# One decoder layer: a quarter of the scan's input blocks by a matmul with B on a diagonal, and one product in 32 on VectorE

**Profile.** One profiled execution on the slowest core, in us unless ns is written; L12 is line 12 of the kernel. 1 busy time (PEld: TensorE's weight loads), 2 busy tenths in 40 slices (PEclk: granted clock), 3 DMA queues, 4 the chain that ended last, 5 costly groups with the idle time before them and its releaser, 6 DMA issues. The chain is left out here.

```text
span 1894.2 us, 31499 instructions
## 1 busy us (share of the span) xinstructions
PE 1546.6 (82%) x10500; PEld 1284.1 (68%) x10500; DVE 1585.4 (84%) x1544; ACT 1455.4 (77%) x2642; POOL 1363.4 (72%) x618
## 2 busy tenths in 40 slices
PE   7977777777778888777888877888887899998897
PEld 3434777777677777766777776777776776777584
DVE  6676999999999999989999999999998425553357
ACT  3657999999999999989999998999996023332242
POOL 0044999999899999979999997999998002220633
PEclk9977999999999999989999998999999979997999
DMA  3003333333323333323333342332333236000464
GB/s 119 9 6 108 109 111 111 106 105 112 122 91 112 108 106 109 134 78 106 108 111 111 111 134 79 110 107 107 111 112 122 90 109 212 0 0 1 149 196 134
DMA packets 84818, 192.88 MB, mean 102 GB/s; under 512 B 9091, under 2 KB 46175, under 8 KB 84719
## 3 DMA queue, kind: packets, MB, share of 16 engines
q1 hardware_dynamic: 81647, 183.13, 28.7%
q0 software_dynamic: 3072, 8.39, 1.5%
HBM read 165.90 MB, written 25.59 MB: 101 GB/s over the span
## 5 line engine op out<-in xcount | busy, mean ns | idle before, releaser
L889 POOL TENSOR_TENSOR prod<-x,C_all 128x1024 f32<-128x1024 f32 x512 | 1219.7, 2398 | 71.7 <-DVE x L804 54.8
L804 DVE TENSOR_TENSOR_SCAN x<-decay,inp 128x1024 f32<-128x1024 f32 x512 | 1149.3, 2270 | 15.0 <-ACT decay L692 5.3
L709 PE MATMUL inp<-ident,inT 128*128 128x128 f32 x4096 | 558.8, 280 | 259.6 <-DVE x L804 133.9
L686 ACT ACTIVATE inT<-duT,B_now 128x256 f32<-128x256 f32 x1792 | 741.5, 500 | 16.4 <-PE inp L709 16.4
L709 PEld LDWEIGHTS inp<-ident,inT 128*128 128x128 f32 x4096 | 451.4, 143 | 353.4 <-ACT inT L686 154.5
L692 ACT ACTIVATE decay<-delta,rates_now 128x1024 f32<-128x1024 f32 x512 | 559.5, 1143 | 11.0 <-DVE x L804 11.0
L717 PE MATMUL yT<-ident,prod 128*128 128x128 f32 x4096 | 538.4, 275 | 2.5 <-POOL prod L889 2.5
L717 PEld LDWEIGHTS yT<-ident,prod 128*128 128x128 f32 x4096 | 470.6, 143 | 5.7 <-POOL prod L889 3.4
L1061 POOL TENSOR_TENSOR p<-p,den 128x1232 f32<-128x1232 f32 x16 | 36.0, 2249 | 119.4 <-DVE den L1025 119.4
L797 DVE TENSOR_SCALAR inT<-duT,B_now 128x256 f32<-128x256 f32 x256 | 116.8, 457 | 0.2 <-PE inp L709 0.2
L489 POOL TENSOR_TENSOR delta<-pos,delta 128x1024 f32<-128x1024 f32 x8 | 18.8, 2354 | 126.4 <-DVE delta L557 126.4
(11 more groups left out here) (182 smaller groups left out, 1174.4 us busy)
## 6 DMA issues: line engine op xcount, KB each, us to landing
C_all<-C_dram SPq DMA_DIRECT2D x256, 512.0 KB, 3.7
xs_dram<-zero SPq DMA_DIRECT2D x2, 2944.0 KB, 17.7
eo_dram<-eo SPq DMA_DIRECT2D x46, 128.0 KB, 2.7
xs<-xs_dram SPq DMA_DIRECT2D x22, 256.0 KB, 3.0
sz_dram<-sz SPq DMA_DIRECT2D x8, 512.0 KB, 2.6
sz_q<-sz_dram SPq DMA_DIRECT2D x4, 1024.0 KB, 6.3
vo_dram<-vo SPq DMA_DIRECT2D x2, 1232.0 KB
vo_in<-vo_dram SPq DMA_DIRECT2D x2, 1152.0 KB
```

The costliest lines, as they stand in the source:

```text
L686: last = nc.scalar.activation(inT[n % N_T][:, c, :], chunks(quarter)[:, c, :], ACT.Identity, scale=B_now[s][:, c, col:col + 1])
L709: last = nc.tensor.transpose(inp[i % N_IN][:, c * P:(c + 1) * P], inT[n % N_T][:, c, k * P:(k + 1) * P], mem["ident"][:])
L804: nc.vector.tensor_tensor_scan(state[i % N_STATE][:], decay[i % N_DECAY][:], inp[i % N_IN][:], 0.0, ALU.mult, ALU.add).then_inc(scan_done, 1)
L889: nc.gpsimd.tensor_tensor(prod[i % N_PROD][:], state[i % N_STATE][:], C_all[n % N_C][:], ALU.mult).then_inc(prod_done, 1)
```

**Timings so far.**

- median of three executions: 1902.89 us
- the profiled execution, its own time: 1896.02 us
- its span: 1894.2 us
- granted TensorE clock, mean: 0.955
- PE busy: 1546.6 us (82%)
- DVE busy: 1585.4 us (84%)
- ACT busy: 1455.4 us (77%)
- POOL busy: 1363.4 us (72%)
- DMA: 192.88 MB, of it written to memory 25.59 MB
- first scan starts, last one starts: 180.2 us, 1454.4 us

**Reference program.**

```python
def step(h, inputs):
    d_t, B_t, C_t, u_t = inputs
    dA = jnp.exp(d_t[:, :, None] * A)
    h = h * dA + (d_t * u_t)[:, :, None] * B_t[:, None, :]
    y_t = jnp.einsum('bdn,bn->bd', h, C_t)
    return (h, y_t)
```

**Patch.** Two of the eight time blocks (`DIAG = 2`) are no longer scaled by ScalarE or VectorE. A matrix in device memory, one for each batch and state, holds B of these 256 time steps on the diagonals of two 128 x 128 squares; TensorE multiplies the unscaled block of `duT` by the square, which scales and transposes it. The matrices are cleared by two DMAs on ScalarE's queue in the first stage, from a zeroed piece of `duT`. The diagonals of the first batch are written in the first stage after both clears, those of the second batch in the first quarter of the scan, one DMA for each state. Each state's squares are loaded beside its row of C, in a ring of four. ScalarE scales six blocks, VectorE none; in each turn VectorE makes the product of tile 17, and GpSimd the other 31.

```diff
+DIAG = 2
+DIAG_ROW = P * (DIAG * P + 1)
+DIAG_STATES = (4, 1)
+DIAG_DMAS = (NS // DIAG_STATES[0] * DIAG, NS)
 ...
+def diagonal(states):
+
+    at = states.rearrange("n (p x) -> p n x", x=DIAG * P + 1)[:, :, 0:DIAG * P]
+    return at.rearrange("p n (c t) -> p c n t", t=P)[:, :, :, 0]
 ...
+                    emptied(sp, ("B", 0, 0))
+                    sp.wait_ge(mem["diag_cleared"], 16 * NB)
+                    for n in range(0, NS, DIAG_STATES[0]):
+                        states = slice(n, n + DIAG_STATES[0])
+                        for c in range(DIAG):
+                            sp.dma_start(diagonal(mem["diag_dram"][0][states, :])[:, c, :], mem["B"][:, BB - DIAG + c, states],
+                                         allow_slow_non_contiguous=True).then_inc(mem["diag_out"], 16)
 ...
+            def clear(b):
+
+                rows = mem["diag_dram"][b][:, 0:P * DIAG * P].rearrange("n (p x) -> p n x", p=P)
+                nc.scalar.dma_start(rows, zeros.unsqueeze(1).broadcast_to([P, NS, DIAG * P])).then_inc(mem["diag_cleared"], 16)
 ...
+            clear(0)
 ...
+            clear(1)
 ...
+                if b == 1 and m == 0:
+                    dve.wait_ge(mem["diag_cleared"], 16 * NB)
 ...
-    STEP_AHEAD = 2
-    ACT_CH = BB - 1
+    ACT_CH = BB - DIAG
     N_T, N_IN, N_DECAY, N_STATE, N_PROD, N_C = 2, 2, 4, 4, 4, 4
     BACK = 8
     Y_HALVES = 2
-
-    IN_FREE, SCAN_FREE, PROD_FREE, SUM_FREE = 3, 4, 8, N_PROD
+    ROW_LOADS = 2 * 16
+    DVE_PRODS = (17,)
+    POOL_TURN, DVE_TURN = TILES - len(DVE_PRODS), len(DVE_PRODS)
+
+    IN_FREE, SCAN_FREE, PROD_FREE, SUM_FREE = QM * N_C, 4, 8, N_PROD
+    DVE_PROD_FREE = 1
 ...
+                if half == 0:
+                    sp.wait_ge(mem["diag_out"], 16 * sum(DIAG_DMAS[:b + 1]))
                 with nc.sync.Fori(0, TURNS) as turn:
                     at = Turn(quarter, turn)
                     for n in range(BODY):
 
-                        sp.wait_ge(prod_done, at.tiles + QM * (n - N_C) + QM + PROD_FREE)
+                        last_k = QM * ((n - N_C) % BODY) + QM - 1
+                        if last_k in DVE_PRODS:
+                            product(sp, at, QM * (n - N_C) + QM - 1)
+                        else:
+                            sp.wait_ge(in_full, at.tiles + QM * (n - N_C) + QM + IN_FREE)
+                        state_n = bass.ds(turn * BODY + n, 1)
+                        block_rows = mem["diag_dram"][b][state_n, 0:P * DIAG * P].rearrange("a (p c t) -> p (a c) t", p=P, c=DIAG)
+                        sp.dma_start(B_diag[n % N_C][:], block_rows).then_inc(row_in[n % N_C], 16)
+                        if quarter == 0:
+
+                            sp.dma_start(diagonal(mem["diag_dram"][1][state_n, :]), mem["B"][:, BB - DIAG:BB, bass.ds(QD * NS + turn * BODY + n, 1)],
+                                         allow_slow_non_contiguous=True).then_inc(mem["diag_out"], 16)
+                        product(sp, at, QM * (n - N_C) + (QM - 1 if last_k not in DVE_PRODS else 0))
                         row = mem["C_dram"][b, bass.ds(turn * BODY + n, 1), :]
-                        sp.dma_start(C_all[n % N_C][:], row.broadcast_to([P, L])).then_inc(C_in[n % N_C], 16)
+                        sp.dma_start(C_all[n % N_C][:], row.broadcast_to([P, L])).then_inc(row_in[n % N_C], 16)
 ...
-                    pe.wait_ge(inT_dve, at.steps + n + 1)
                 pe.wait_ge(scan_done, at.tiles + i - N_IN + 1 + SCAN_FREE)
-                for c in range(BB):
-                    last = nc.tensor.transpose(inp[i % N_IN][:, c * P:(c + 1) * P], inT[n % N_T][:, c, k * P:(k + 1) * P], mem["ident"][:])
+                for c in range(ACT_CH):
+                    nc.tensor.transpose(inp[i % N_IN][:, c * P:(c + 1) * P], inT[n % N_T][:, c, k * P:(k + 1) * P], mem["ident"][:])
+                if k == 0:
+                    pe.wait_ge(row_in[n % N_C], at.row_loads + (n // N_C + 1) * ROW_LOADS)
+                quarter = at.quarter + 1 if n >= BODY and at.ends else at.quarter
+                for c in range(ACT_CH, BB):
+                    last = nc.tensor.matmul(inp[i % N_IN][:, c * P:(c + 1) * P], chunks(quarter)[:, c, k * P:(k + 1) * P], B_diag[n % N_C][:, c - ACT_CH, :],
+                                            start=True, stop=True)
                 last.then_inc(in_full, 1)
 ...
-            def form(at, n):
-
-                s, col = divmod(n, SUB)
-                if col == 0:
-                    dve.wait_ge(cols_done, at.subs + s + 1)
-                quarter = at.quarter + 1 if n >= BODY and at.ends else at.quarter
-                for c in range(ACT_CH, BB):
-                    last = nc.vector.tensor_scalar(inT[n % N_T][:, c, :], chunks(quarter)[:, c, :], B_now[s % 2][:, c, col:col + 1], None, ALU.mult)
-                last.then_inc(inT_dve, 1)
-
             def scan(at, i):
                 dve.wait_ge(in_full, at.tiles + i + 1 + IN_FREE)
                 dve.wait_ge(decay_done, at.tiles + i + 1)
-                dve.wait_ge(prod_done, at.tiles + i - N_STATE + 1 + PROD_FREE)
+                product(dve, at, i - N_STATE)
                 nc.vector.tensor_tensor_scan(state[i % N_STATE][:], decay[i % N_DECAY][:], inp[i % N_IN][:], 0.0, ALU.mult, ALU.add).then_inc(scan_done, 1)
+
+            def multiply(at, i):
+
+                n = i // QM
+                dve.wait_ge(scan_done, at.tiles + i + 1 + SCAN_FREE)
+                dve.wait_ge(row_in[n % N_C], at.row_loads + (n // N_C + 1) * ROW_LOADS)
+                dve.wait_ge(summed, at.tiles + i - N_PROD + 1 + SUM_FREE)
+                nc.vector.tensor_tensor(prod[i % N_PROD][:], state[i % N_STATE][:], C_all[n % N_C][:], ALU.mult).then_inc(prod_dve, 1)
 ...
-                    if k == 0 and (not end or n + STEP_AHEAD < BODY):
-
-                        dve.wait_ge(in_full, at.tiles + QM * n + QM + IN_FREE)
-                        form(at, n + STEP_AHEAD)
+                    if i - 1 in DVE_PRODS:
+                        multiply(at, i - 1)
 ...
+                        if i in DVE_PRODS:
+                            continue
                         n, k = divmod(i, QM)
-                        if k == 0:
-                            pool.wait_ge(C_in[n % N_C], at.C_loads + n // N_C * 16 + 16)
+                        if k == 0 or i - 1 in DVE_PRODS:
+                            pool.wait_ge(row_in[n % N_C], at.row_loads + (n // N_C + 1) * ROW_LOADS)
                         pool.wait_ge(scan_done, at.tiles + i + 1 + SCAN_FREE)
                         pool.wait_ge(summed, at.tiles + i - N_PROD + 1 + SUM_FREE)
                         nc.gpsimd.tensor_tensor(prod[i % N_PROD][:], state[i % N_STATE][:], C_all[n % N_C][:], ALU.mult).then_inc(prod_done, 1)
 ...
+        mem["diag_dram"] = [nc.dram_tensor(f"diag_dram{b}", [NS, DIAG_ROW], F32, kind="Internal").ap() for b in range(NB)]
```

More of the change, by code:

```diff
@@ L309, in stage_mixer_in @@
         log_step, delta_done, du_done = sem("log_step"), sem("delta_done"), sem("du_done")
+        zeros = duT[:, 1, 0, 0:DIAG * P]
         N_W2 = 3
@@ L499, in _ @@
                 last = nc.vector.memset(quad_bias[:, k:k + 1], -LOG1P_SCALE * centre)
+            last = nc.vector.memset(zeros, 0.0)
             last.then_inc(set_done, 1)
@@ L607, in stage_scan @@
         sz = sb("sz_q", [P, QM, L])
+        B_diag = [sb(f"B_diag{i}", [P, DIAG, P]) for i in range(N_C)]
         inp = [ctx.enter_context(nc.psum_tensor(f"inp{i}", [P, L], F32)) for i in range(N_IN)]
@@ L614, in stage_scan @@
         x_again = [decay[i][:].rearrange("p (n d) -> p n d", d=D) for i in range(N_DECAY)]
-        ld_skip, sz_in, ld_w, ld_x = sem("ld_skip"), sem("sz_in"), sem("ld_wout"), sem("ld_x_again")
-        ld_cx = sem("ld_cx")
-        C_in = [sem(f"C_in{i}") for i in range(N_C)]
+        ld_start, sz_in, ld_x = sem("ld_start"), sem("sz_in"), sem("ld_x_again")
+        row_in = [sem(f"row_in{i}") for i in range(N_C)]
         zeros_set, warmed = sem("zeros_set"), sem("warmed_exp")
         cols_done = sem("cols_done")
-        inT_act, inT_dve = sem("inT_act"), sem("inT_dve")
+        inT_act = sem("inT_act")
         in_full = sem("in_full")
@@ L623, in stage_scan @@
         scan_done = sem("scan_done")
-        prod_done = sem("prod_done")
+        prod_done, prod_dve = sem("prod_done"), sem("prod_dve")
         summed = sem("summed")
@@ L635, in __init__ @@
                 self.b, self.half = divmod(quarter, QD)
+                self.turns = quarter * TURNS + turn
                 self.ends = isinstance(turn, int) and turn == TURNS - 1
@@ L639, in __init__, with product @@
                 self.subs = quarter * (NS // SUB) + turn * (BODY // SUB)
-                self.C_loads = quarter * (NS // N_C * 16) + turn * (BODY // N_C * 16)
+                self.row_loads = quarter * (NS // N_C * ROW_LOADS) + turn * (BODY // N_C * ROW_LOADS)
+        def product(eng, at, i):
+            back, j = divmod(i, TILES)
+            pool_before = sum(1 for t in range(j + 1) if t not in DVE_PRODS)
```

(32 more changed lines are left out.)

**After the run.** The edit cost 0.87% of the run time.

The changed kernel takes 1917.19 us, the median of six executions (1910.73 to 1918.73), against 1898.03 us for the kernel before (1895.22 to 1904.32): a ratio of 1.0087, with a 95% interval from 1.0063 to 1.0111. It is slower by 0.9%. The time lies inside the range that was given, on the other side of the kernel before.

The account below looks back on a forecast made before the run. GpSimd was taken to bound the scan, at 76.0 us per turn against 77.9 before. The sum was 1903 - 30 (scan) + 3 (TensorE) + 5 (delay ahead of the scan) = 1881 us, range 1853 to 1920.

Parts of the forecast that it names:

- ScalarE bounds before at 4.87 us for a state, with GpSimd close: In a quarter of the scan, ScalarE never idles at 4.87 us per state; GpSimd follows at 4.84.
- VectorE loses its scaling. GpSimd now bounds: In the scan, GpSimd makes 31 of 32 products per turn; 76.0 us with the hold-up, against 77.9 before.
- The product on VectorE holds GpSimd up by about 1 us: In each turn of the scan, the one product on VectorE should delay GpSimd by about 1 us.
- GpSimd's product at 2.42 us: In the scan, four GpSimd products in 9.68 us, 2.42 each, so 31 take 75.0 us per turn.
- The forecast gain of 30 us: In the scan, 1.9 us less per turn of 16 states, 30 us in 16 turns.
- What passes between quarters stays: At changes between quarters of the scan, the time was taken to stay as before.
- TensorE close to the bound, minus 3 us: In the scan, a tile takes TensorE 2.28 of the 2.4 us available; 3 us taken off the gain.
- Zeros and single elements ahead of the scan, 5 us of delay: Ahead of the scan, zeros take about 100 us, ending near 120, then single elements 50 us; 5 us of delay.
- The named way to the slower side: Single elements take 100 us instead of 50, the scan starts 50 us later, kernel 1925 us; slower had chance 0.25.

**Why the prediction was wrong.**

The prediction was 1881 us, faster by 1.2%, and the kernel became slower by 0.9%, 1917 against 1898 us. The main cause: VectorE makes, every eight states, two copies of 64 and 16 elements per partition by tensor_scalar, and in the changed kernel nearly every pair takes 3 to 5 us, because it waits until GpSimd has no product left to do. The copies went from 10.5 to 116.3 us in all. With only their instruction changed to a tensor_reduce, the same changed kernel took 1818.7 us, 98 us less and 4% faster than the kernel before; the kernel before with that edit alone stayed at 1898.4 against 1897.6.

- **ScalarE bounds before at 4.87 us for a state, with GpSimd close (right for the first quarter).** There a turn took 78.0 us. In the other three quarters the turns away from a change of quarter took 76.9 to 77.0 us: VectorE had no idle time there, with 4.8 us for two scans and a scaling, and ScalarE, at 78.0 us for a turn, used up a lead that it had won at the change. So VectorE's own round was a limit as well, and that round the change made shorter. Taken down to six scalings ScalarE no longer bounds: with the copies' waits removed the kernel ran a turn in 73.2 us.
- **"VectorE loses its scaling. GpSimd now bounds" (the step that failed).** It took VectorE's other work at its old price. The price of a tensor_scalar there depends on whether GpSimd has a product in hand. Before, VectorE needed 4.8 us for a state and GpSimd 2 x 2.35 = 4.70, so GpSimd was waiting for the next scan when the copies came, and they took 0.16 us each. The sign was in the kernel before: most of its scalings last until 0.15 us after the end of the product that GpSimd has in hand. Without the scaling two scans take 2 x 2.19 = 4.38 us and two products 4.67; GpSimd lags and VectorE must wait for it. A kernel before that only left the scalings out, with nothing added, took 1919.6 us, and 1832.9 with tensor_reduce copies. So the new wait does not come from the matmul or the transfers, but from VectorE being ahead. GpSimd pays also: in the changed kernel it stands idle for 138.0 us waiting for scans, where it was 54.8 us before.
- **The product on VectorE holds GpSimd up by about 1 us (right).** It lasts 1.20 us, and with the copies by tensor_reduce the run of 43 GpSimd products across one such took 101.40 us, 1.1 more than 43 x 2.333. The step saw that the two engines exclude each other for this instruction, and did not ask it for the copies.
- **GpSimd's product at 2.42 us (mis-sized).** The stretch that it came from was one in which GpSimd kept step with the others. At its own pace a product takes 2.33 us, 2.36 with the hold-up by VectorE's product spread over them, so a turn without the copies' waits is 73.2 us and not 76.0. The forecast gain of 30 us was there to be had more than twice over: 1898 - 1819 = 79 us, 73.4 of it between the first and the last start of a scan (1274.2 to 1200.8 us).
- **"What passes between quarters stays" (not so once the waits are gone).** With the copies by tensor_reduce the three turns that hold a change of quarter took 83.7 us each, where the kernel before took 90.2 to 92.9; that is more than the 4 us or so that an ordinary turn gained.
- **TensorE close to the bound, minus 3 us (no bound).** In the changed kernel tiles follow each other every 2.18 us, TensorE waiting 0.22 us of it for the scan, so its own work is 1.96 us a tile and not 2.28. With its real products replaced by plain transposes the kernel took 1911.8 us instead of 1917.2, and the two intervals of the ratio to the kernel before overlap. The pauses cost TensorE something too: after one of 3 us its granted clock was 0.50, the lower of its two levels (1.2 GHz), and eight blocks took 1.92 us instead of 1.04. What that adds to the kernel's time was not measured apart.
- **Zeros and single elements ahead of the scan, 5 us of delay (the sum nearly right, its terms not).** The two 8192 KB clears took 26.4 us each, not 50, and had landed by 74 us, not 120. The 50 us for the single elements had no row behind them: the 32 DMAs were issued within 20 us and had landed within 25. All was done by 103.4 us, 70 us before it was needed. The first scan was 3.3 us later for another reason, for the larger part: TensorE waits 2.28 us for a square and for the row of C before it can finish the first tile, and the copies ahead of the first tile start 0.7 us later.
- **The named way to the slower side** was single elements that land late and a scan that starts 50 us later. It did not happen, so the chance of 0.25 for slower came true by a way that was not named; the loss was within the scan, which lasted 1295.8 us from the first start to the last instead of 1274.2.

The Trainium skill, "SBUF — State Buffer", section "Who interferes with whom", calls the shared port pair an exclusive lock held for a whole instruction. The trace agrees that the copies are blocked and not slowed; but their waits of up to 4.9 us are longer than one product of 2.33, and reach to the end of GpSimd's run. Why a waiting copy sometimes gets its turn after the product in hand and sometimes only after two stays open.

**What to carry to other kernels.**

Before work is taken off VectorE, list its small copies and scalings by tensor_scalar that run beside GpSimd, and ask whether GpSimd will have work queued when they come: if VectorE becomes the faster of the two, each of them can cost all that GpSimd has queued, here one or two products, and pauses of TensorE and ScalarE too. Here a tensor_reduce over an axis of one made such a copy without the wait; that single edit was worth 98 us in the changed kernel and nothing in the one before. When a busy engine's time does not fall with its work, look for a line that the diff leaves alone and whose mean duration has changed.

**What the runs showed of the hardware.**

- A VectorE tensor_scalar of 16 to 64 elements per partition lasts 0.16 us where GpSimd is between two products and 0.5 to 4.9 us when GpSimd has products of 2.33 us queued; in the changed kernel 30 of 31 pairs of copies ended with GpSimd's run. A copy did not always get its turn between two products: in the changed kernel at 730.9 us one did, and the one from 688.56 on had to let two products pass.
- A tensor_reduce of the same elements took 0.16 to 0.19 us at the same places, with no wait.
- The scan, with one operand in PSUM, ran at 2.19 us for 1024 elements beside GpSimd's products at 2.33 us, in the changed kernel and in the one that only leaves scalings out.
- 8192 KB from a zeroed tile to device memory took 26.4 us, 318 GB/s, where 2944 KB took 17.7 us from another; a DMA of 512 single float32 elements landed about 5 us after its issue.
